# Loading a later stage's weights during the stage before it, and reordering loads at two starts

### Which function is being tuned?

```python
x = _layernorm(x + _L0_attn_ref(x, mask, weight, bias))       # block-sparse linear, 1024 x 1024
x = _layernorm(x + _L0_xattn_ref(x, ctx_1024, ctx_1024, 0, m)) # 32 heads of 32 against 375 context rows
x = _layernorm(x + _L0_ffn_ref(x, ...))                       # 256 slots, top 8, gated
x = _layernorm(x + _L1_attn_ref(x, weight_qkv, weight_proj))  # causal self-attention, 32 heads of 128
x = _layernorm(x + _L1_xattn_ref(x, ctx_1024, ctx_1024, 0, m)) # cross attention again
x = _layernorm(x + _L1_ffn_ref(x, A_w, B_w, Wq_w, keys))      # 64 experts of rank 8, top 16
return x                                                      # x: 16 batches x 112 rows x 1024, float32
```

### Which lines change?

Four parts. (1) The expert parts are loaded by the second stage's own queue, behind its last feature matmul and ahead of the last stores of rows, into two SBUF tiles (`both_hi`, `both_lo`) that the second and third stages share: their first part held `x_hi`, `x_lo`, their last the parts being split. The sixteen pieces in turns 0 and 1 of the third stage are gone. (2) The first stage's sixteen tables are issued by ACT between weight tiles, two behind each, where SP issued them behind the update weights. (3) At the start of the third stage the first rows are waited for before keys and values are issued; the second halves of the keys come behind the first queries and the second half of the values later; the identity matrix stays in SBUF from the first stage, and PE waits for the small inputs (mask among them) at the router's keys instead of at its first instruction. (4) In the first stage POOL makes the low part of the next batch's rows only when the normalisation of the batch before it is done.

```diff
@@ token_stage, names
-        ident = sb("ident", [P, P])
+        ident = io["ident_sb"]
-            a_hi, a_lo = sb("a_hi", [P, KT, BN], F32R), sb("a_lo", [P, KT, BN], F32R)
+            a_hi, a_lo = (x[:, 0:KT * BN].rearrange("p (k n) -> p k n", k=KT) for x in io["both"])
-            b_hi, b_lo = sb("b_hi", [P, 4, D], F32R), sb("b_lo", [P, 4, D], F32R)
+            b_hi, b_lo = (x[:, KT * BN:].rearrange("p (k n) -> p k n", k=4) for x in io["both"])
-            small = [(ident[:], io["ident"]), (rq[:], io["rq"]), (rkeysT[:], io["rkeysT"]), (nmask[0:S, :], io["mask"])]
+            small = [(rq[:], io["rq"]), (rkeysT[:], io["rkeysT"]), (nmask[0:S, :], io["mask"])]
@@ token_stage, SP
-            def load_tables():
+            def load_update():
                 sp.wait_ge(chunk_done, 2 * KT)
...
-                for dst, src in tables:
-                    sp.dma_start(dst, src).then_inc(ld_tables, 16)
...
                 if not first and t == -1:
-                    for h in range(2):
-                        load_keys(0, h)
-                    for h in range(2):
-                        load_values(0, h)
+                    sp.wait_ge(ld_x, 16)
+                    load_keys(0, 0)
+                    load_values(0, 0)
...
                     load_queries(t + 1, 0)
+                    if not first and t == -1:
+                        load_keys(0, 1)
...
-                    if first or t >= 0:
-                        load_values(t + 1, 0)
+                    load_values(t + 1, 0 if first or t >= 0 else 1)
@@ token_stage, POOL
                     pool.wait_ge(x_hi_ok, w.next(x_hi_ok))
+                    if on(2):
+                        pool.wait_ge(x_ok, t + 3)
                     p.tensor_tensor(x_lo[:], xt[:], x_hi[:].bitcast(F32), ALU.subtract).then_inc(split_x, 1)
@@ token_stage, PE
             def router_keys():
+                pe.wait_ge(small_in, 16 * len(small))
...
-                if not first and t == -2:
-                    pe.wait_ge(small_in, 16 * len(small))
...
-                    if not first and (t, n) in ((1, 19), (2, 3)):
-                        pe.wait_ge((ld_a, ld_b)[t - 1], 16 * 8)
+                    if not first and (t, n) == (1, 19):
+                        pe.wait_ge(io["experts_in"], 16 * 6)
@@ token_stage, ACT
                     nc.scalar.copy(w0_hi[:, k, :], stage[(KT + k) % NST]).then_inc(chunk_hi, 1)
+                    for dst, src in tables[2 * k:2 * k + 2]:
+                        act.dma_start(dst, src).then_inc(ld_tables, 16)
...
-                    if not first and t in (0, 1) and n % 3 == 0 and n < 24:
-                        load_expert(t, n // 3)
@@ self_attention
-        x_hi, x_lo = sb("x_hi", [P, KT, TH], F32R), sb("x_lo", [P, KT, TH], F32R)
+        x_hi, x_lo = (x[:, 0:KT * TH].rearrange("p (k t) -> p k t", k=KT) for x in io["both"])
-        part_hi, part_lo = sb("part_hi", [P, 2, 512], F32R), sb("part_lo", [P, 2, 512], F32R)
+        part_hi, part_lo = (x[:, KT * TH:].rearrange("p (h t) -> p h t", h=2) for x in io["both"])
...
+            sp.wait_ge(expert_stored, 32 * 8)
+            sp.wait_ge(feat_ok, feat_count(GROUPS - 1, UNITS - 1, 1))
+            for chunks in (slice(0, 4), slice(4, 7), slice(7, 8)):
+                for dst, src in zip(io["both"], (io["expert_hi"], io["expert_lo"])):
+                    sp.dma_start(dst[:, D * chunks.start:D * chunks.stop].bitcast(F32),
+                                 src[:, chunks, :].rearrange("p m n -> p (m n)")).then_inc(io["experts_in"], 16)
             store_rows(1)
-            sp.wait_ge(expert_stored, 32 * 8)
```

More of the change, by code:

```diff
@@ L183, in token_stage @@
             chunk_done, chunk_masked, chunk_hi = s("chunk_done"), s("chunk_masked"), s("chunk_hi")
-            ld_blocks, sums_ok, ld_tables, ld_bias, ld_u, u_split = (
-                s(n) for n in ("ld_blocks", "sums", "ld_tables", "ld_bias", "ld_u", "u_split"))
+            sums_ok, ld_tables, ld_bias, ld_u, u_split = (
+                s(n) for n in ("sums", "ld_tables", "ld_bias", "ld_u", "u_split"))
             rk_ok, rkT_ok, values_ok, u_val_ok, rr_ok = s("rk"), s("rkT"), s("values"), s("u_val"), s("rr")
@@ L198, in token_stage @@
             chunk_in = [s(f"chunk_in{i}") for i in range(NST)]
-            small = [(ident[:], io["ident"]), (nmask[0:S, :], io["mask"])]
+            small = [(blocks[:], io["blocks"]), (ident[:], io["ident"]), (nmask[0:S, :], io["mask"])]
             tables = [(wrT[:], io["wrT"]), (keysT[:], io["keysT"]), (wr[:], io["wr"]),
@@ L204, in token_stage @@
         else:
-            r_ok, r_hi_ok, ld_a, ld_b = s("r"), s("r_hi"), s("ld_a"), s("ld_b")
+            r_ok, r_hi_ok = s("r"), s("r_hi")
             rq, rkeysT = sb("rq", [16, D]), sb("rkeysT", [16, NE])
-            small = [(ident[:], io["ident"]), (rq[:], io["rq"]), (rkeysT[:], io["rkeysT"]), (nmask[0:S, :], io["mask"])]
+            small = [(rq[:], io["rq"]), (rkeysT[:], io["rkeysT"]), (nmask[0:S, :], io["mask"])]
         def live(t):
@@ L327, in body @@
                 if first and t == -2:
-                    load_tables()
+                    load_update()
                 if not first and on(2):
@@ L545, in block_sums @@
             def block_sums():
-                pe.wait_ge(ld_blocks, 16)
+                pe.wait_ge(small_in, 16 * len(small))
                 pe.wait_ge(chunk_done, KT)
                 pe.matmul(turned[:, 0, 0:KT * 32], blocks[:], brow[:], start=True, stop=True).then_inc(sums_ok, 1)
-                pe.wait_ge(small_in, 16 * len(small))
             def slot_tables(n):
@@ L812, in load_small @@
             def load_small():
-                if first:
-                    act.dma_start(blocks[:], io["blocks"]).then_inc(ld_blocks, 16)
                 for dst, src in small:
@@ L840, in high_router @@
                 nc.scalar.copy(r_both[:, :, 0, :], turned[:, 0, :].rearrange("p (k e) -> p k e", k=KT)).then_inc(r_hi_ok, 1)
[L842 to L846, removed]
             def body(t, w, on):
@@ L1204, in self_attention @@
         mixed = banks[:, 1:5, 0:P].rearrange("p b (j t) -> p j b t", j=QPG)
-        ident, causal = sb("ident", [P, P]), sb("causal", [P, 32])
+        ident, causal = io["ident_sb"], sb("causal", [P, 32])
         gate, half_exp = sb("gate", [P, NBLK]), sb("half_exp", [P, 1])
@@ L1311, in _ @@
             sp.dma_start(pair[:], blocks[:, :, COL_LEARNED:COL_VAR + 1]).then_inc(ld_gate, 16)
-            for dst, src in ((ones, "ones"), (w1, "gate_w1"), (gb, "gate_bias"), (ident, "ident")):
+            for dst, src in ((ones, "ones"), (w1, "gate_w1"), (gb, "gate_bias")):
                 sp.dma_start(dst[:], io[src]).then_inc(ld_gate, 16)
@@ L1377, in _ @@
                         pool.wait_ge(expert_stored, 32 * j)
-                    hi, lo = (x.rearrange("p h t -> p (h t)") for x in (part_hi[:], part_lo[:]))
+                    hi, lo = (x.rearrange("p h t -> p (h t)") for x in (part_hi, part_lo))
                     src = raw[:, i % 2, :]
@@ L1623, in weighted @@
                         norm((STORE0, STORE1)[G // NKV] + c, acc[:, c, :], y_ok)
-            act.wait_ge(ld_gate, 16 * 5)
+            act.wait_ge(ld_gate, 16 * 4)
             nc.scalar.activation(t_g[:], pair[:, :, 0], ACT.Tanh, scale=0.5).then_inc(tanh_ok, 1)
@@ L1836, in stage @@
         return kept, used
+    shared = ExitStack()
+    io["ident_sb"] = shared.enter_context(nc.sbuf_tensor("ident_sb", [P, P], F32))
+    io["experts_in"] = shared.enter_context(nc.semaphore("experts_in"))
     held0, sems0 = stage(token_stage, nc, 0, io, [])
+    io["both"] = [shared.enter_context(nc.sbuf_tensor(name, [P, 8 * D], F32R)) for name in ("both_hi", "both_lo")]
     held1, sems1 = stage(self_attention, nc, io, sems0)
@@ L1845, in _ @@
         def _(pool):
-            for one in sems2:
+            for one in sems2 + [io["experts_in"]]:
                 pool.sem_clear(one)
     held2.close()
+    shared.close()
 def layouts(a):
```

### What does the profiler show before the change?

The page is one execution under the profiler, slowest core; times in us unless marked ns, Lnnn a source line. Parts: engine busy times, 40 slices in busy tenths (PEclk is TensorE's granted clock), DMA queues, the critical chain, the costliest instruction groups (busy, mean ns, idle before and its releaser), DMA issues. The chain is left out here.

```text
span 3286.3 us, 67042 instructions
## 1 busy us (share of the span) xinstructions
PE 3090.8 (94%) x25912; PEld 2573.5 (78%) x25912; DVE 1837.1 (56%) x4632; ACT 1342.1 (41%) x3692; POOL 872.4 (27%) x751
## 2 busy tenths in 40 slices
PE   4999999996899999999999999999999689999997
PEld 3888888874688888888878888888887578888886
DVE  6788888886434433443253333333243468888885
ACT  2777777774211111111111111111111477777784
POOL 2222222212323332343235332443233001111110
PEclk8999999997799999999999999999999799999999
DMA  8777777762123212231144111221121775555551
GB/s 267 180 182 199 191 183 189 175 165 81 64 68 88 84 39 65 84 91 52 52 161 148 52 58 61 81 78 52 58 65 59 203 196 151 150 149 149 149 144 46
DMA packets 228350, 386.87 MB, mean 118 GB/s; under 512 B 56145, under 2 KB 177585, under 8 KB 228034
## 3 DMA queue, kind: packets, MB, share of 16 engines
q1 hardware_dynamic: 224978, 373.59, 41.2%
q10 hardware_dynamic: 3056, 8.99, 0.9%
HBM read 291.59 MB, written 90.91 MB: 116 GB/s over the span
## 5 line engine op out<-in xcount | busy, mean ns | idle before, releaser
L751 ACT ACTIVATE L_probs<-L_masked,L_least 112x375 f32<-112x375 f32 x1024 | 627.0, 614 | 114.6 <-DVE L_least L887 108.7
L887 DVE CUSTOM_DVE_ANT_0 L_masked<-L_scores,L_nmask 112x375 f32<-112x375 f32 x1024 | 551.5, 544 | 162.4 <-PE L_scores L482 126.3
L1449 PE MATMUL sa_banks<-sa_x_hi,sa_w_hi 128*128 128x480 f32 (+2 forms) x1536 | 559.2, 364 | 2.0 <-DVE sa_x_lo L1710 2.0
L487 PEld LDWEIGHTS L_turned<-L_ident,L_probs 112*125 112x125 f32 x3072 | 457.4, 190 | 124.0 <-issue 42.3
L1449 PE MATMUL sa_banks<-sa_x_hi,sa_w_lo 128*128 128x480 f32 (+2 forms) x1536 | 549.7, 358 | 0.0
L487 PE MATMUL L_turned<-L_ident,L_probs 112*125 112x112 f32 x3072 | 528.5, 281 | 22.1 <-DVE L_probsT L881 17.7
L1449 PE MATMUL sa_banks<-sa_x_lo,sa_w_hi 128*128 128x480 f32 (+2 forms) x1536 | 549.2, 358 | 0.0
L482 PE MATMUL L_scores<-L_krep,L_qrep 128*112 128x376 f32 x1024 | 418.9, 410 | 10.9 <-DMA L_qrep<-query_parts 9.0
L746 ACT COPY L_probsT<-L_turned 125x336 f32<-125x336 f32 x768 | 336.3, 438 | 166.3 <-PE L_turned L487 161.3
L1751 DVE TENSOR_TENSOR sa_acc<-sa_acc,sa_banks 128x512 f32<-128x512 f32 x224 | 154.1, 688 | 416.8 <-PE sa_banks L1508 416.8
L1508 PE MATMUL sa_banks<-sa_p_hi,sa_o_hi 128*128 128x512 f32 x896 | 365.4, 408 | 0.0
(11 more groups left out here) (293 smaller groups left out, 5085.0 us busy)
## 6 DMA issues: line engine op xcount, KB each, us to landing
L_qrep<-query_parts SPq DMA_DIRECT2D x256, 224.0 KB, 6.2
sa_raw<-in_wqkvU_dram SPq DMA_DIRECT2D x96, 512.0 KB, 3.5
L_krep<-ctx_parts SPq DMA_DIRECT2D x256, 188.0 KB, 4.3
sa_raw<-in_wprojU_dram SPq DMA_DIRECT2D x64, 512.0 KB, 3.5
query_parts<-L_qT_hi SPq DMA_DIRECT2D x64, 224.0 KB, 9.0
query_parts<-L_qT_lo SPq DMA_DIRECT2D x64, 224.0 KB, 10.0
L_xcur<-x SPq DMA_DIRECT2D x32, 448.0 KB, 4.7
L_val<-in_ctx_dram SPq DMA_DIRECT2D x64, 187.5 KB
```

Source lines behind the costliest of these rows:

```text
L487: mm = pe.transpose(turned[0:TC, m % 2, S * j:S * j + S], probs[0:S, m % 4, TC * j:TC * j + TC], ident[0:S, 0:S])
L751: nc.scalar.activation(probs[0:S, e % 4, :], masked[0:S, e % 4, :], ACT.Exp, bias=least[0:S, e:e + 1], scale=-1.0, accum_out=rsum[0:S, e:e ...
L887: v.tensor_tensor_reduce(out=masked[0:S, n % 4, :], in0=scores[0:S, (NH * t + n) % 3, 0:T], in1=nmask[0:S, :], scale=1.0, scalar=HUGE, op0 ...
L1449: mm = pe.matmul(feat[u % 2][i][:, 0:t.stop - t.start], a[:, u % 2, k, :], b[:, k, t], start=(n == 0), stop=(n == 3 * KT - 1))
```

### How long did it take before?

| what | value |
|---|---|
| time, median of 3 runs (lowest to highest) | 3288.41 us (3285.53 to 3290.49) |
| time of the profiled execution, its span | 3288.13 us, 3286.3 us |
| mean granted TensorE clock, profiled execution | 0.971 |
| PE, PEld, DVE, ACT, POOL busy | 94%, 78%, 56%, 41%, 27% |
| DMA queue q1, share of 16 engines | 41.2% |

### What was predicted before the run?

The prediction took TensorE to bound the kernel nearly everywhere except the starts of the first and third stages. Terms of 15 + 4 + 1 = 20 us took 3288 to 3268 us, range 3259 to 3278.

### Faster or slower?

Run time went down by 1.1%.

The changed kernel takes 3252.57 us (median of 4 runs, 3250.62 to 3256.68) against 3289.36 us (4 runs, 3285.53 to 3290.49): a ratio of 0.9889, 95% interval 0.9874 to 0.9905, or 36.8 us less. The forecast was 20 us less. The profiled execution has a span of 3254.9 us, 31.4 us under the one before.

What follows compares the result with a forecast made beforehand.

Steps and rivals of the forecast that it cites:

- the later low part gives VectorE a freer normalisation, about 1 us in all: First stage: GpSimd making the low part later was to free VectorE's normalisation, gaining about 1 us in all.
- the prediction's opening premise: Whole kernel: TensorE bounds it nearly everywhere; the change acts only at the starts of the first and third stages.
- Start of the third stage: Third stage's start: earlier rows, quicker query loads and no residual wait in turn 1, together about 15 us.
- 4 to 5 us for loading the rows alone: Third stage, TensorE's first turn: rows loaded alone and the identity kept start it 4 to 5 us earlier.
- 2 us for the queries: Third stage's start: fewer keys and no expert pieces ahead of the queries' loads take about 2 us off.
- 8.8 us for the wait in turn 1: Third stage, turn 1: without expert pieces delaying the residual's rows, TensorE's 8.8 us loss goes.
- The 8.4 MB of expert loads hidden behind the second stage: Second stage's end: loads need 32 us at 260 GB/s, some 50 us are left; expected hidden, last row stores included.
- The strongest way to slower: Second stage ends 15 us later behind expert loads, tables slow weight tiles by 6 us: 3292 us; slower given 0.03.
- Start of the first stage: First stage, 40 to 80 us: 1.6 MB of tables leave the busy DMA stretch, counted as 4 us.

### Why was the prediction wrong in size?

The direction was right, and the largest gain was not in the sum. The main cause of the miss, and the largest single piece of the measured 36.8 us, is a collision of VectorE and GpSimd that stood in nearly every turn of the first stage (15 of its 16 normalisations) and that the new wait takes away. Before, GpSimd's subtraction for the low part of the next rows (2.1 us) started together with VectorE's normalisation of 112x1024 values and stretched it from 0.81 us to 2.65 us; the wait sets one behind the other. A steady turn falls from 44.1 to 43.3 us and the first stage's 16 turns from 695.6 to 680.4 us. All six kernels traced divide by that wait and by nothing else that was changed: 680.4 to 683.3 us for these turns with it, 693.7 to 698.0 us without. With that wait taken out of the changed kernel, the time was 3270.1 us beside 3291.8 us of the kernel before, a gain of 22 us where the full change gains 37, so the wait is worth 15 us; added alone to the kernel before, it brought 3277.0 us, again 15 us. With the subtraction early and only the release of its input buffer late, which puts off the load of the next rows as the wait does, the kernel took 3273.5 us and the turns were 44.1 us: the later load has no part in it.

**The step that failed: "the later low part gives VectorE a freer normalisation, about 1 us in all".** The mechanism was named and the term mis-sized. In the two pairs of kernels that differ by the wait alone it measured 13.4 and 14.5 us in the turns, and 2.9 and 0.1 us at the start. No row was given for the 1 us, and the prediction's opening premise, that TensorE bounds the kernel and the change acts only at the two starts, left the turns between them out. Two rows of the trace before had the answer: the same operation on the same shape took 2448 ns on the mean in one place and 810 ns in the other, and the longer one comes once a turn. A held instruction stands there as busy time, not as a wait, so no list of waits shows it on its own engine. TensorE, busy 77.8 of 80 us in these turns (320 to 400 us), did not hide all of it, since VectorE also copies out what TensorE waits for (0.40 us for `L_probsT` in the rows that follow). TensorE's timeline around the collision (start us, length us, what, idle before), before and then after:

```profile
418.46 0.40 PE L482 MATMUL L_scores<-L_krep,L_qrep 128*112 128x376 f32 x1
...
422.84 0.58 PE L487 MATMUL L_turned<-L_ident,L_probs 112*125 112x112 f32 x3 [0.40 <-DVE L_probsT L881]
...
424.95 0.60 PE L623 MATMUL L_spare<-L_route,L_qaug 65*112 65x512 f32 x1
```

```profile
405.52 0.40 PE L482 MATMUL L_scores<-L_krep,L_qrep 128*112 128x376 f32 x1
...
409.42 0.58 PE L487 MATMUL L_turned<-ident_sb,L_probs 112*125 112x112 f32 x3
...
411.39 1.02 PE L623 MATMUL L_spare<-L_route,L_qaug 65*112 65x512 f32 x2
```

The same stretch of work, from that score to the route matmul, takes 6.49 us before and 5.87 us after: of 1.84 us by which VectorE was held, 0.6 us reach TensorE here, and the whole turn is 0.8 us longer.

The collision's form in these traces is a hold, not a slowdown: in all 15 cases the normalisation ends some 0.55 us after GpSimd's subtraction ends, though it starts from 0.07 us behind the subtraction's start to 0.19 us ahead of it. The Trainium skill, "SBUF — State Buffer", section "Who interferes with whom", states that VectorE and GpSimd share one pair of SBUF ports as an exclusive lock that the first to issue holds for its whole instruction, and that `tensor_scalar` is among the VectorE operations that can ask for it. The trace agrees in the turn shown, with GpSimd 0.01 us ahead and VectorE done 0.54 us behind it. In the two turns where VectorE has the head start, the latest 0.19 us, GpSimd's addition of the residual ahead of the subtraction is still running. One of these turns before, and the same turn after, where the normalisation overlaps the addition ahead of it by 0.23 us and is not stretched:

```profile
595.89 2.85 DVE L455 TENSOR_SCALAR L_xnew<-L_xb,L_mv,L_rstd 112x1024 f32<-112x1024 f32 x1
...
594.83 1.29 POOL L386 TENSOR_TENSOR L_attn<-L_attn,L_xcur 112x512 f32<-112x512 f32 x1 [0.20 <-DVEq L900]
596.08 2.12 POOL L438 TENSOR_TENSOR L_x_lo<-L_xt,L_x_hi 128x896 fp32r<-128x896 f32 x1
```

```profile
579.76 0.81 DVE L455 TENSOR_SCALAR L_xnew<-L_xb,L_mv,L_rstd 112x1024 f32<-112x1024 f32 x1
...
578.70 1.29 POOL L384 TENSOR_TENSOR L_attn<-L_attn,L_xcur 112x512 f32<-112x512 f32 x1 [0.21 <-DVEq L891]
```

Read together, only the last 0.55 of the normalisation's 0.81 us waited for GpSimd. That is worked out from these spans, and no run varied the start by itself.

**Start of the third stage: right in sum, less so in its parts.** It was put at 4 to 5 us for loading the rows alone, 2 us for the queries and 8.8 us for the wait in turn 1, about 15 in all. The traces give 3.5 us up to the first score, 1.7 us in turn 0 and 9.7 us in turn 1, 14.9 in all. The match to a tenth is luck: turns 0 and 1 alone differed by 3.0 us between two kernels that share the code of the third stage.

**The 8.4 MB of expert loads hidden behind the second stage: right.** Its matmuls took 1758.9 us before and 1759.7 us after. The loads are issued from 2495.8 us on and have all landed by some 2519 us, 30 us before the stage's last matmul ends at 2548.8 us; the stretch moves 365 GB/s, faster than the 260 that the estimate used. The strongest way to slower that was named, last stores held up by these loads so that the stage ends 15 us later, did not occur. With the loads put back into turns 0 and 1 under the new order, the kernel took 3276.2 us, 21 us over the full change, more than the 11.4 us that the turns show against the old order. So under the new order of keys the pieces cost more than under the old; which transfer stood in the way was not taken apart.

**Start of the first stage: near in sum (4 us forecast for moving the sixteen small tables out of it, 5.0 measured with the wait), not in its parts.** The tables moved without the wait brought the first score forward by 2.1 and 3.0 us in two kernels, the wait without the tables by 0.1 us, both by 5.0 us (5.4 in a kernel that differs in the third stage only). With the wait alone the DMA engines stayed 99% busy from 40 to 80 us, and of the 3.5 us by which the waits for normalised rows shrank, 1.9 came back as a longer wait for the queries behind them (4.8 instead of 2.9 us) and 1.4 as a new one.

**Given back at the end.** The profiled execution of the changed kernel takes 47.9 us from the last score to its end against 43.9 us before, with TensorE's clock at half for part of it (the last section has the rows). These 4.0 us are most of the gap between the 31.4 us by which the two spans differ and the 36.8 us of the medians. The other three executions of the changed kernel had mean granted clocks of 0.975 to 0.976 where this one had 0.973, and spans 4.0 to 6.1 us shorter; where in them the clock fell is not on record.

### What carries over to other kernels?

Look in the profile for the same operation on the same shape with two durations; the longer one may be held by something, and what runs beside it on the timeline is the first suspect. Price such a hold by how often it occurs, not once, and do not take a TensorE that is busy 97% of the time as cover for it. A bulk load of weights belongs in a stretch where transfers are idle, and two changes to a stretch that DMA limits should be priced together, since one alone may give its gain back in the next wait.

### What did the runs show of the hardware that was not expected?

The hold does not touch every VectorE instruction. While GpSimd adds the residual (418.23 to 419.52 us before), VectorE's scores instruction, one of whose inputs comes from PSUM, takes its usual 0.55 us. But a smaller scaling of 256 columns is held in both kernels. The rows show, for the kernel before, a turn in which it meets the addition and, below, the last one, which has no GpSimd instruction beside it:

```profile
396.32 1.18 DVE L965 TENSOR_SCALAR L_slot_w<-L_slot_w,L_sm 112x256 f32<-112x256 f32 x1
...
396.07 1.29 POOL L386 TENSOR_TENSOR L_attn<-L_attn,L_xcur 112x512 f32<-112x512 f32 x1 [4.43 <-DVEq L900]
...
798.49 0.35 DVE L965 TENSOR_SCALAR L_slot_w<-L_slot_w,L_sm 112x256 f32<-112x256 f32 x1
```

Held, it takes 1.18 us, more than the free normalisation of 1024 columns, and ends 0.14 us behind GpSimd's addition; free, it takes 0.35 us. So the changed kernel still holds VectorE for some 0.8 us a turn in this place. Setting these two apart was not tried.

The granted TensorE clock fell in one profiled execution and not in another over the same work. The end of the changed kernel, and the same work in the kernel before with nothing but the wait added (busy PE, PEld, DVE, ACT, POOL, then the clock, DMA share and GB/s):

```profile
3217.00:3227.00 10.00, 7.69 (x37) 5.87 (x35) 5.52 (x10) 1.06 (x2) 1.55 (x4) 0.71 0.15 47
3227.00:3237.00 10.00, 7.94 (x29) 5.76 (x29) 3.72 (x15) 1.13 (x3) 0.00 (x0) 0.78 0.00 0
```

```profile
3239.80:3249.80 10.00, 7.68 (x49) 5.84 (x48) 6.32 (x15) 1.55 (x4) 1.56 (x4) 1.00 0.15 47
3249.80:3259.80 10.00, 7.93 (x36) 5.64 (x35) 4.31 (x12) 0.65 (x2) 0.00 (x0) 1.00 0.00 0
```

In the first the clock goes from its full level (2.4 GHz) to half (1.2 GHz) for 10.2 us and back within these 20 us, after 10 us in which TensorE was busy 9.23 us; in the other it stays full after 10 us with 9.22 us. 66 matmuls fit where 85 fit in the other. The last score is 47.9 us from the end in the first, and 43.6 to 45.3 us in four other kernels measured. Of the six kernels traced, the three that load the expert parts during the second stage show a fall here (0.71 and 0.78 in these two stretches of the changed kernel, 0.83 and 1.00 in the other two), and the three that load them in turns 0 and 1 show none. With one traced execution of each, whether the change brings it about is not shown.
